# Loading the attribute rows of a batch as blocks of 112, 15 and 1 partitions instead of 127 and 1

**Profiler page.** How to read it: one execution, slowest core, us unless ns; L and a number is a source line. 1 busy time by engine, 2 the same in 40 slices (tenths; PEclk the granted TensorE clock), 3 DMA queues, 4 the chain that set the end, 5 groups by cost and what they waited for, 6 DMA issues and landing times.

```text
span 4970.0 us, 92754 instructions
## 1 busy us (share of the span) xinstructions
PE 3726.0 (75%) x18848; PEld 2300.1 (46%) x18956; DVE 3443.7 (69%) x13252; ACT 2168.6 (44%) x4510; POOL 2967.1 (60%) x3448
## 2 busy tenths in 40 slices
PE   4650019999977899877899798899678775688776
PEld 1220004447843355533566688888523443234443
DVE  8860027545675487764576688888888788987888
ACT  0000002673314588844455344444326555155666
POOL 2432335436767599877233366666667577675877
PEclk6775559999989999999999999999889998899999
DMA  1111134668844688644788555555447776477776
GB/s 53 46 46 40 41 53 144 213 231 271 279 131 142 210 270 262 226 133 155 240 269 269 176 172 170 167 166 166 130 140 223 235 228 207 120 219 237 236 229 193
DMA packets 551185, 887.00 MB, mean 178 GB/s; under 512 B 106502, under 2 KB 161429, under 8 KB 550765
## 3 DMA queue, kind: packets, MB, share of 16 engines
q1 hardware_dynamic: 361242, 609.56, 38.9%
q10 hardware_dynamic: 135427, 168.59, 9.8%
q0 software_dynamic: 54096, 104.47, 7.8%
HBM read 545.11 MB, written 337.20 MB: 178 GB/s over the span
## 4 chain that ended last, share of the span: by engine, by line
PE 34%; DVE 18%; ACTq 13%; issue 10%; POOL 8%; DVEq 7%; DMA 5%; SPq 3%; ACT 1%; POOLq 0%; another core or an unknown queue 0%
ACTq L1233 13%; PE ps L1493 12%; DVEq L68 6%; POOL got L680 5%; DVE stat L1073 4%; PE ps L1616 3%; PE ps L1615 3%; DVE hit L1021 3%; PE ps L1521 2%; PE ps L1625 2%; DVE hid L1174 2%; PE ps L1553 2%; PE ps L1552 2%; DVE mv L1079 2%; POOL x2T L696 2%
## 5 line engine op out<-in xcount | busy, mean ns | idle before, releaser
L716 POOL TENSOR_TENSOR rstd<-vare,neg_half 128x4 f32<-128x4 f32 x686 | 699.4, 1020 | 620.4 <-DVE vare L1086 617.6
L1289 ACT ACTIVATE xout<-res,shift,rstd 128x128 f32<-128x128 f32 x1176 | 482.9, 486 | 425.7 <-POOL shift L719 409.9
L1493 PE MATMUL ps<-hit,got 128*128 128x512 bf16 x1148 | 457.5, 399 | 239.4 <-DVE hit L1021 118.9
L1114 DVE TENSOR_TENSOR nT<-sums,ps 128x512 f32<-128x512 f32 x490 | 335.8, 685 | 350.5 <-PE ps L1531 286.5
L1493 PE MATMUL ps<-hit,rest 128*128 128x512 bf16 x1148 | 457.4, 398 | 98.5 <-DVE hit L1021 97.4
L1264 ACT ACTIVATE evac<-ps 128x512 f32<-128x512 f32 x392 | 234.1, 597 | 675.5 <-PE ps L1493 659.4
L680 POOL DMA_INDIRECT got<-nodes_l,sorted_by_dst x392 | 398.4, 1016 | 159.7 <-issue 105.5
L1493 PE MATMUL ps<-hit,tail 128*128 128x512 bf16 x1148 | 456.0, 397 | 1.4 <-issue 0.2
L1493 PEld LDWEIGHTS ps<-hit,got 128*128 x1172 | 118.5, 101 | 583.3 <-issue 486.1
L1249 ACT ACTIVATE ps<-zeros 128x512 f32<-128x512 f32 x588 | 344.2, 598 | 29.5 <-SPq L414 7.6
L680 POOL DMA_INDIRECT got_pair<-in_x,sorted_by_dst x196 | 198.4, 1012 | 200.8 <-PE ps L1493 127.6
(11 more groups left out here) (265 smaller groups left out, 10237.2 us busy)
## 6 DMA issues: line engine op xcount, KB each, us to landing
nodes_l<-xout SPq DMA_DIRECT2D x196, 256.0 KB
xin<-nodes_l SPq DMA_DIRECT2D x196, 256.0 KB, 2.7
sums<-sums_l SPq DMA_DIRECT2D x196, 256.0 KB
sums_l0a<-evac_pair ACTq DMA_DIRECT2D x98, 256.0 KB
sums_l<-evac_pair ACTq DMA_DIRECT2D x98, 256.0 KB
sums<-sums_l0a SPq DMA_DIRECT2D x98, 256.0 KB
sums_l0b<-evac ACTq DMA_DIRECT2D x98, 256.0 KB
sums<-sums_l0b SPq DMA_DIRECT2D x98, 256.0 KB
```

The costliest lines, as they stand in the source:

```text
L716: pool.tensor_tensor(rstd[:, n, at, :], vare[:, n, at, :], neg_half[:, :], ALU.pow)\
L1114: dve.tensor_tensor(nT[:, slot % 4, :], sums[:, slot, :], ps[:, bank + slot % 2, :], ALU.mult).then_inc(s["nT"].sem, 1)
L1289: last = act.activation(dest[:, slot % ring, k, :], rows[:, slot % rows.shape[1], k, :], ACT.Identity, bias=shift[:, n, at, k:k + 1], scal ...
L1493: last = pe.matmul(into, part.rearrange("p a d -> p (a d)"), w.hit[:, i % w.hits, :], start=False, stop=False, skip_group_check=True)
```

**Old kernel.**

| | us |
|---|---|
| Time, median of 3 runs | 4971.06 (4969.9 to 4978.57) |
| Time of the profiled execution | 4971.85 |
| Its span | 4970.0 |
| PE busy | 3726.0 (75%) |
| DVE (VectorE) busy | 3443.7 (69%) |
| POOL (GpSimd) busy | 2967.1 (60%) |
| ACT (ScalarE) busy | 2168.6 (44%) |
| ACTq L1233, share of the chain that ended last | 13% |

**Computes.**

```python
edge_index = jnp.stack([src, dst])
x = _layernorm(x + _L0_gnn_ref(x, edge_index, edge_weight, ...))           # two rounds of messages
x = _layernorm(x + _L1_gnn_ref(x, edge_index, ...))
x = _layernorm(x + _L2_gnn_ref(x, edge_attr_128, edge_index, 50000, ...))
x = _layernorm(x + _L3_gnn_ref(edge_index, edge_type_1001, x, ...))

# in _L2_gnn_ref, the only reader of the attributes (25000 x 128, float32):
dst = edge_index[1]
aggregated = jax.ops.segment_sum(edge_attr, dst, num_segments=num_nodes)
```

**Change tried.** The load of 127 partitions of a batch becomes two loads, of partitions 0 to 111 and of 112 to 126. The load of the last partition, which 27 of the 49 batches have, stays as it is. The semaphore's count that GpSimd waits for follows. The same bytes go to the same places.

```diff
             v, full, k = t["edge_attr_128"], FULL_PARTS * TILES, b * K
             held = row[:, b % ROW_RING, :, FIELDS:FIELDS + D].bitcast(F32)
-            parts = [(held[0:FULL_PARTS, :, :], v[0:full, :].rearrange("(p k) d -> p k d", k=TILES)[:, k:k + K, :])]
+            whole = v[0:full, :].rearrange("(p k) d -> p k d", k=TILES)
+            parts = [(held[lo:hi, :, :], whole[lo:hi, k:k + K, :]) for lo, hi in ((0, P - 16), (P - 16, FULL_PARTS))]
             if k + K <= REST:
                 parts.append((held[FULL_PARTS:FULL_PARTS + 1, :, :], v[full + k:full + k + K, :].rearrange("(a k) d -> a k d", a=1)))
             return parts
 
         def rows_in(b):
 
-            return 16 * sum(1 + (i * K + K <= REST) for i in range(b % ROW_RING, b + 1, ROW_RING))
+            return 16 * sum(2 + (i * K + K <= REST) for i in range(b % ROW_RING, b + 1, ROW_RING))
```

**Forecast.** The prediction took the core to wait for attribute-row loads while edges are sorted by destination; removing that wait starts GpSimd's last copy 346 us earlier, 4971 - 346 = 4625 us. It predicted 4624 us, range 4595 to 4660.

**Outcome.** The edit saved 6.5% of the run time.

| | before | after |
|---|---|---|
| Time, median, us | 4970.48 (4 runs, 4967.23 to 4978.57) | 4648.18 (4 runs, 4645.06 to 4652.61) |
| Span of the profiled execution, us | 4970.0 | 4645.4 |
| Last of GpSimd's 49 copies starts, us | 683.20 | 355.96 |
| Sorted records read by VectorE, us | 707.49 | 380.27 |
| First load of the first edge stage issued, us | 712.1 | 384.9 |

The ratio is 0.935, with a 95% interval of 0.9334 to 0.9366: the kernel is 322 us faster. The first stage ends 327.2 us earlier; all the stages behind it together take 2.6 us more (4970.0 - 712.1 = 4257.9, and 4645.4 - 384.9 = 4260.5).

A forecast was written before the change was run, and what follows sets the result against it.

The forecast's parts named there:

- 127 partitions can't be divided and go through one DMA engine: Attribute-row loads during the sort by destination: 254 KB in 12.7 us is 20 GB/s, about one engine; 112 partitions use all sixteen.
- 12.7 us as the time to issue the load of 127 partitions: Attribute-row loads: issue takes 12.717 us at the median, holding up GpSimd's copy in 45 of 49 batches, 329.9 us in all.
- all of GpSimd's 346 us on the path: Sort by destination: forty-ninth copy starts 346 us earlier, all on the path, since VectorE idled 372.88 us before the sorted records.
- GpSimd's pace without the wait: Sort by destination: unblocked, GpSimd starts a batch every 5.80 us, so the forty-ninth copy starts at 337 us instead of 683.20.
- a few microseconds of TensorE's clock: First edge stage: TensorE idles less ahead of it, which may return a few microseconds of clock.
- strongest way to no gain: Attribute-row loads: split doesn't help, 13.2 us pace stays, extra issues make about 4980 us; same given 0.02, slower 0.02.

**Why the prediction was right, and where it was off.**

**The cause of the gain.** The forecast took it that 127 partitions can't be divided and go through one DMA engine, and that a block of 112 goes through all sixteen. That is shown, and it is the main cause of the 322 us: the loads of 127 partitions used one engine and came 13.16 us apart, and GpSimd waited 329.9 us for them; in blocks of 112 and 15 they used sixteen, and GpSimd waited for none. From 29 to 33 us, where these loads alone move anything, the queue ran at 20 GB/s before; after the change over 90% of sixteen engines were busy at the peaks, at some 300 GB/s. From 60 to 120 us it kept 6.7% of sixteen engines busy before, which is 1.07 engines. With blocks of 113 and 14 partitions, as many loads and almost the same block, it was 7.5%, 1.2 engines, and the kernel took 4913.1 us against 4648.2 with 112 and 15; 113 is a prime as 127 is. With blocks of 122 and 5 it was 13.1%, 2.1 engines, and the kernel took 4653.9 us; 122 is 2 x 61. One engine moved 18 to 20 GB/s in all of them. Two engines were already enough for all but 6 us of the gain. Other counts weren't looked at.

The Trainium skill, "DMA: Bandwidth & Descriptors", section "Why a DMA increments its semaphore by 16 and not by 1", states the rule: the largest number up to 16 that divides the slowest dimension of both access patterns, and it has 127 partitions as an example with one engine. The runs agree with it: the loads of 113, 122 and 127 partitions came 12.2, 6.99 and 13.16 us apart, and the blocks of 112 had over 90% of sixteen engines busy.

**A row read too simply.** The forecast took 12.7 us as the time to issue the load of 127 partitions. In the batches that also load one partition, the load of 127 was issued in 0.29 to 0.5 us, and the load of one partition behind it took 12 to 16 us; in the others each load of 127 took about 13.2. The long issue is the wait behind the load ahead. The sum didn't suffer, since it went by the pace of the batches and not by this time.

**On the path.** The forecast put all of GpSimd's 346 us on the path, because VectorE stood idle for 372.88 us before it could read the sorted records. That held: the last copy started 327.2 us earlier, the stage ended 327.2 us earlier, and VectorE still waited for the records, 38.45 us:

```profile
380.27 0.34 DVE L941 COPY keys_s<-sorted_by_dst 128x196 f32<-128x196 f32 x1 [38.45 <-DMA sorted_by_dst<-records_by_dst]
```

VectorE's own work ended at 380.3 - 38.5 = 341.8 us instead of 334.6, so it did lose 7 us beside the busier GpSimd, off the path.

**The term that was mis-sized** is GpSimd's pace without the wait. The forecast measured 5.80 us on one batch of before, from 64.69 to 70.49, and gave it to all 49: 48 x 5.80 = 278 us, the last copy at 337. It took 299.3 us, to 356.0. The batch that was measured fell into a stretch in which VectorE did other work; from 189 to 209 us it does four comparisons of 5.15 us each, both operands in SBUF, and one GpSimd instruction is held for each: 15.5 us. In the changed kernel the 196 scatters took 203.0 us, 14 more than at 0.96 to 0.98 each, and the 49 copies 16.4 us, 5.6 more than at 0.22. Together that is 19.5 of the 21 us, 15.5 of them in that stretch. Shown: with these comparisons done twice the last copy started 17.7 us later, although VectorE had 38.5 us to spare, and with the comparisons in 28 pieces of 0.86 us it started 8.5 us earlier. The trace of before had the holds in it, scatters of 5.07, 4.74 and 4.77 us, as the longest durations of the row; they cost little there beside GpSimd's wait for the loads, and the forecast's sum has no term for them.

The Trainium skill, "SBUF — State Buffer", section "Who interferes with whom", says that a VectorE instruction with two SBUF inputs contends with a GpSimd instruction that reads SBUF, and that the port pair they share is an exclusive lock. The trace agrees, with 4.3 to 5.1 us for an instruction of 0.22 or 0.96; no run changed where the operands lie. The section infers that such a VectorE instruction wouldn't stop GpSimd from writing DMA descriptors; here the indirect DMA, which also reads its places from SBUF, was held all the same, and the measurement decides.

**The rest.** The forecast hoped for a few microseconds of TensorE's clock in the first edge stage, since TensorE idles less ahead of it. They didn't come: the granted clock from 8 to 68 us after that stage's start was 0.86 before and after. The first edge stage and all behind it took 4260.5 us instead of 4257.9. So 346 us became 327 by GpSimd's pace (21 us more, of which its first copy, 1.8 us earlier, gives back some) and 325 of span by the stages behind, 322 in the medians. The prediction of 4624 us was 24 us too low, inside its range of 4595 to 4660.

**The other side.** The forecast's strongest way to no gain was that the long issue comes with any count other than 128. With blocks of 112 and 15 the loads were issued in 0.5 us at the median and 1.5 at most, and GpSimd waited for none, which rules it out.

**What to carry to other kernels.**

Look at the partition count of each DMA on a hardware queue: here a prime count made 254 KB take 13 us, and with a multiple of sixteen cut off, at the price of one more small DMA, nothing waited for the loads any more. It is enough that the loads are about as fast as what they feed: with two engines, 6.99 us a load, the kernel was within 6 us of the best. A long issue time at the same size as a short one elsewhere in the trace is the sign to look for, and the load at fault can be the one ahead of it in the queue. When a wait goes away, the pace behind it has to be read over the whole stretch and not from one free batch, and the longest durations of a row tell what the wait was hiding.

**What the runs showed of the hardware that was not expected.**

A DMA queue's long issue can stand at the wrong load: a load of 127 partitions was issued in 0.29 us, and the load of one partition behind it, 2 KB, in 16.14.

GpSimd's indirect DMAs are held by VectorE's comparisons of two SBUF operands: a scatter of 0.96 us took about 4.8 us beside comparisons of 5.15 us, one for each of them, and 1.24 to 1.57 us beside comparisons of 0.86. It goes both ways. Ahead of the sort, VectorE's first comparisons and GpSimd's squares of the relation rows meet; before, GpSimd took 2.64 us and VectorE's four comparisons 22.71, and after the change GpSimd took 7.04 us and VectorE's four 20.37:

```profile
13.65 22.71 DVE L799 TENSOR_TENSOR member<-iota_t,bin_f 128x4802 bf16<-128x4802 f32 x4
...
28.70 2.64 POOL L659 TENSOR_TENSOR rel_sq<-rel_in 91x1408 f32<-91x1408 f32 x1 [25.03 <-DMA rel_in<-in_L_gnn_rel_emb]
```

```profile
13.70 20.37 DVE L800 TENSOR_TENSOR member<-iota_t,bin_f 128x4802 bf16<-128x4802 f32 x4
...
29.43 7.04 POOL L660 TENSOR_TENSOR rel_sq<-rel_in 91x1408 f32<-91x1408 f32 x1 [25.76 <-DMA rel_in<-in_L_gnn_rel_emb]
```

The fourth comparison took 7.49 us before and 5.15 after. The load of the relation rows arrived 0.73 us later, at 29.43, and GpSimd no longer started ahead of that comparison (it began at 28.87 before, and at 28.92 after). The first copy of a batch started 1.8 us earlier (56.69 instead of 58.50). In the kernels with blocks of 113 and of 122, GpSimd started at 28.90 and 28.65, ahead again, the fourth comparison took 7.49, and the first copies started at 58.0 and 59.2. Why the load arrived later stays open.
